# Placing four output-projection tiles in a row in a Mamba-2 layer between two MoE blocks

## Chip, core and metric

The kernel runs on one core of a Trainium2 chip. The metric is device time in microseconds for one execution; a lower one is better. The engines are TensorE (PE, matrix products; its weight loads are PEld), VectorE (DVE), ScalarE (ACT), GpSimd (POOL) and SyncE (SP, which issues the transfers here). Each runs its own instructions in order and waits for the others on semaphores.

## What is computed

Input is x, 2 sequences of 1024 tokens of 512 float32 values. The block is `x + 0.5 FFN(LN(x))`, then `x + Mamba2(LN(x))`, then the FFN step again. The FFN is a mixture of 8 experts, 2 per token, plus a shared one. The change lies in the Mamba-2 layer alone:

```python
proj = hidden_states @ W_in.T                 # z | x, B, C | dt
xBC  = silu(causal_conv4(xBC) + conv_b)       # 4 taps, one filter per channel
dt   = softplus(dt + dt_bias);  A = -exp(A_log)
Y_diag = einsum('bclhn,bcshn,bhcls,bcshp->bclhp', C_c, B_c, Lmat, x_dt)
states = einsum('bclhn,bhcl,bclhp->bchpn', B_c, decay_states, x_dt)   # scan over chunks
Y_off  = einsum('bclhn,bhcpn,bhcl->bclhp', C_c, prev_states, exp(A_cum))
g  = (Y_diag + Y_off + D * x) * silu(z)
gn = g * rsqrt(mean(g * g) + 1e-5) * norm_w
out = gn @ W_out.T                            # 4096 -> 512
```

There are 64 heads of 64 values (4096 inner channels) and 128 state values.

## The kernel before

`mamba_phase` handles one sequence (`k`) after the other. Inner channels are taken in 16 groups (`gi`, G = 16) of 256, that is 4 heads and two halves of 128 (`ct` = 0, 1). Tokens are taken in two blocks (`b` = 0, 1) of 512, each of 4 chunks or tiles of 128. One (`gi`, `b`) is a unit `U`, and each engine has one function `slot(k, gi, b)` for it, so there are 32 slots per sequence. Slots are called even where b = 0 and odd where b = 1. The first and the last slot have an order of their own, the first and the last group stand outside the loop, and the others run in a `Fori` loop.

Every float32 product is made as three products of a high and a low part: `project` (lines 2013 to 2015) makes one 128 x 512 bank of the input projection in 12 matmuls, and `project_out` (lines 2047 to 2049) one tile of 128 tokens of the output projection in 6.

A slot does three things at once. It finishes unit U (state steps, diagonal product, gate), it prepares the next unit (`project_x` into `p_proj`, convolution, silu, `project_z`, transposes `rows`), and it makes the output projection of the unit before (`gp`, `bp`). On PE the order is written by hand:

- `off(0)`, `start(0)`: the part of Y from the carried state, and the state that chunk 0 adds. Each `off(c)` needs the state after chunk c - 1 from DVE (`next_state`, line 1780), which needs POOL's `decayed` (line 1323).
- `project_x` of half 0, then `diag(0)` and `diag(1)`, the diagonal product.
- `off(1)`, `start(1)`, output tiles 0 and 1, `project_x` of half 1.
- `off(2)`, `start(2)`, output tiles 2 and 3.
- `off(3)`, `start(3)`, `project_z` of half 0, `rows` 0 (transposes, line 2063), `project_z` of half 1, `rows` 1.

An even slot prepares an odd block of the same group, and its convolution has for each of the three steps a small second instruction (the halo, line 1693) that takes in the last tokens of the block before. An odd slot has none, but ACT copies the halo (line 1436) ahead of its first tap.

On DVE, in `slot`: `conv(0, ...)` after ACT's first tap (line 1437), `carry_of(1)` (line 1767), `next_state(1)`, two `add_skip`, the additions of output tiles 0 and 1 (`add_out`, `accumulate`, line 1719), `conv(1, (1,))`, `carry_of(2)`, `next_state(2)`, `conv(1, (2, 3))`, the additions of tiles 2 and 3, `carry_of(3)` and so on to the gate. ACT has in a row: the tap of half 0, two sets of exponentials (lines 1499 and 1503) for chunks 0 and 1, the tap of half 1, those of chunks 2 and 3, a table load, the silu of both halves (line 1451), then silu of z and the squares.

Output tile t goes to bank `t % 2` of `p_out`, and DVE's `accumulate` adds it into `total`. The waits around it are in `project_out` and `accumulate`:

```python
# project_out, PE
if t >= 2 or not young:
    pe.wait_ge(s_acc, U * TPB + t - 1)
# accumulate, DVE
dve.wait_ge(s_pout, U * TPB + t + 1)
```

`young` is for the first unit that goes to the output projection, where no bank has been used.

Of the kernel before, what the change touches and what calls it, by code (L numbers as in the profile page):

```python
# [21 lines left out]
TPB = BLK // P  # L22
# [969 lines left out]
def mamba_phase(nc, phase, x, batches, w, spent):  # L992
# [17 lines left out]
    CPB = TPB  # L1010
# [8 lines left out]
    with ctx:  # L1019
# [110 lines left out]
        def layer_norm_of(k):  # L1130

            lns.x_tile = lambda t: x[:, k * T + t, :]
            banks = (p_y_flat, p_st[:, :]) if k == 0 else (p_proj[:, 0, :], p_proj[:, 1, :])
            lns.psum = lambda t: banks[t % 2].rearrange("p (k c) -> p k c", k=KT)
# [22 lines left out]
        def unit(k, gi, b):  # L1157

            u = gi * NB + b
            return u + k * UNITS, u + NB + k * CONVS  # L1160

        def carried(k, gi, b, c):

            return gi * (NB * CPB - 1) + (k * G * (NB * CPB - 1) + b * CPB + c)
# [511 lines left out]
        def _(dve):  # L1676
# [38 lines left out]
            def accumulate(U, b, t):  # L1715

                dve.wait_ge(s_pout, U * TPB + t + 1)
                tile = b * TPB + t
                dve.tensor_tensor(total[:, tile, :], p_out[:, t % 2, :], total[:, tile, :],  # L1719
                                  ALU.add).then_inc(s_acc, 1)  # L1720
# [32 lines left out]
            def slot(k, gi, b, first=False, second=False, last=False, group0=False, nearly=False):  # L1753
# [4 lines left out]
                gp, bp = (gi, 0) if b == 1 else (gi - 1, 1)  # L1758
# [23 lines left out]
                def add_skip(ct):  # L1782

                    dve.wait_ge(s_diag, U * 2 + 2)
                    dve.scalar_tensor_tensor(p_y[:, ct, :], xs[:, b, ct, :], skip[:, bass.ds(gi * CT + ct, 1)],
                                             p_y[:, ct, :], ALU.mult, ALU.add).then_inc(s_y, 1)
# [9 lines left out]
                def conv(ct, steps):  # L1796
                    if not last:
                        conv_x(k, gn, bn, ct, steps)

                def add_out(t):  # L1800
                    if not first:
                        accumulate(U - 1, bp, t)
# [31 lines left out]
                    add_out(0)  # L1834
                for ct in range(CT):
                    add_skip(ct)
                if not last:
                    for t in range(2):
                        add_out(t)
                conv(1, (1,))  # L1840
                carry_of(2)
                next_state(2)
# [4 lines left out]
                if more:  # L1847
                    add_out(1)
                if not last:
                    for t in range(2, CPB):  # L1850
                        add_out(t)
                next_stats(1)
                carry_of(3)
# [36 lines left out]
            for k in range(batches):  # L1890
# [105 lines left out]
                with dve.Fori(1, G - 1) as gi:  # L1996
                    slot(k, gi, 0)
                    slot(k, gi, 1)
# [9 lines left out]
        def _(pe):  # L2008
# [10 lines left out]
            def project_x(k, gi, b, ct, first=False):  # L2019
                U, V = unit(k, gi, b)  # L2020
                if first:
                    pe.wait_ge(s_conv, conv_end(k, -1, 1, ct))
                else:
                    pe.wait_ge(s_zs, U * CT - CT + ct + 1)
                if b == 0:
                    pe.wait_ge(s_split_x, (gi + (k * (G + 1) + 1)) * 4 + 2 * ct + 2)
                project(p_proj[:, ct, :], ct, b).then_inc(s_px, 1)
# [8 lines left out]
            def project_out(k, gi, b, tiles, young=False):  # L2036
                U, _ = unit(k, gi, b)
                for t in tiles:
                    if t == 0:
                        pe.wait_ge(s_glo, U * CT + CT)  # L2040
                        if b == 0:
                            pe.wait_ge(s_split_out, (gi + k * G) * 4 + 4)
                    if t >= 2 or not young:
                        pe.wait_ge(s_acc, U * TPB + t - 1)
                    c = slice(t * P, (t + 1) * P)
                    for ct in range(CT):
                        pe.matmul(p_out[:, t % 2, :], g_hi[:, ct, c], out_lo[:, ct, :], start=(ct == 0), stop=False)  # L2047
                        pe.matmul(p_out[:, t % 2, :], g_hi[:, ct, c], out_hi[:, ct, :], start=False, stop=False)  # L2048
                        last = pe.matmul(p_out[:, t % 2, :], g_lo[:, ct, c], out_hi[:, ct, :], start=False,  # L2049
                                         stop=(ct == CT - 1))  # L2050
                    last.then_inc(s_pout, 1)
# [29 lines left out]
            def slot(k, gi, b, first=False, second=False, last=False):  # L2081
                U, V = unit(k, gi, b)
                gn, bn = (gi, 1) if b == 0 else (gi + 1, 0)
                gp, bp = (gi, 0) if b == 1 else (gi - 1, 1)

                def off(c):

                    if (b, c) == (0, 0):
                        return
                    s = (b * CPB + c) * P  # L2090
                    pe.wait_ge(s_state, carried(k, gi, b, c))
                    if k > 0 or not (first and c == 1):
                        pe.wait_ge(s_car, carried(k, gi, b, c) - 1)
                    for ct in range(CT):
                        mm = pe.matmul(p_off[:, ct, :], state[:, 2 * ct:2 * ct + 2, :].rearrange("p h d -> p (h d)"),  # L2095
                                       bc[:, 1, s:s + P], start=True, stop=True)
                    if (b, c) == (NB - 1, CPB - 1):
                        mm.then_inc(s_st, 1)

                def start(c):  # L2100

                    if (b, c) == (NB - 1, CPB - 1):
                        return
                    if (b, c) == (0, 0) and not first:
                        pe.wait_ge(s_car, carried(k, gi, 0, 0))
                    if c % 2 == 0:
                        pe.wait_ge(s_xend, U * 2 + c // 2 + 1)
                    pe.matmul(p_st[:, 0:GC], b_rows[:, b * CPB + c, :],
                              xend[:, c, :, :].rearrange("p h d -> p (h d)"), start=True,
                              stop=True).then_inc(s_st, 1)  # L2110

                def diag(j):

                    pe.wait_ge(s_mix, U * CPB + 2 * j + 2)
                    pe.wait_ge(s_xdt, U * 2 + j + 1)
                    if j == 0 and not first:
                        pe.wait_ge(s_glo, U * CT)
                    for c in (2 * j, 2 * j + 1):
                        for h in range(GH):
                            rows_of = slice(h % 2 * HD, (h % 2 + 1) * HD)  # L2120
                            mm = pe.matmul(p_y[rows_of, h // 2, c * P:(c + 1) * P], xdt[:, c, h, :], mix[:, c, h, :],  # L2121
                                           start=True, stop=True)
                    mm.then_inc(s_diag, 1)

                def next_columns(*tiles):
                    if last and k + 1 < batches:
                        if tiles[0] == 0:
                            pe.wait_ge(s_zs, U * CT + CT)
                            layer_norm_of(k + 1)
                        lns.transposes(pe, k + 1, tiles)  # L2130

                off(0)
                start(0)
                if not last:
                    project_x(k, gn, bn, 0)
                diag(0)
                if not first:
                    diag(1)
                off(1)
                start(1)  # L2140
                if not (first or last):
                    project_out(k, gp, bp, range(2), second)
                if not last:
                    project_x(k, gn, bn, 1)
                else:
                    next_columns(0, 1)
                    project_out(k, gp, bp, (0,))
                off(2)
                start(2)
                if last:  # L2150
                    next_columns(2, 3)
                    project_out(k, gp, bp, (1,))
                if first:
                    diag(1)
                elif not last:
                    project_out(k, gp, bp, range(2, TPB))
                off(3)
                start(3)
                if last:
                    next_columns(4, 5)  # L2160
                    if k + 1 < batches:
                        dt_columns(k + 1, 0)
                    project_out(k, gp, bp, (2,))
                    next_columns(6, 7)
                    project_out(k, gp, bp, (3,))
                else:
                    project_z(k, gn, bn, 0)
                    rows(k, gn, bn, 0)
                    project_z(k, gn, bn, 1)
                    rows(k, gn, bn, 1)  # L2170
# [157 lines left out]
```

## Time and profile before

| | us |
|---|---|
| median of three runs | 2352.37 |
| lowest and highest | 2347.73 and 2355.15 |
| the profiled execution, its own time | 2347.73 |
| its span in the trace | 2345.9 |
| PE busy | 2155.4 (92%) |
| DVE, ACT, POOL busy | 1472.1, 1431.6, 1377.1 |
| mean granted clock of PE, of full speed | 0.965 |

The trace is of one execution, its times count from the start of the span. The first FFN fills about the first 360 us, the Mamba layer goes on to about 1985 us, with a switch from the first to the second sequence at about 1125 to 1260 us, and the second FFN follows. The page's part 2 cuts the span in 40 slices and has a digit of tenths for each engine in each:

```profile
PE   5799996799999999999888999999999997689997
DVE  6432267577777767676867676777777776742226
PEclk8999997999999999999988999999999998799999
```

A row of a timeline has start, duration, engine, line, operation, output and inputs, and in brackets for how long the engine was idle just before and what ended that.

### The profile page before, as it was taken

How to read it: one execution, taken by the hardware profiler on the slowest of the kernel's cores; microseconds unless marked ns; L12 is line 12 of the kernel's file. 1: busy time of each engine (PE TensorE's matmuls, PEld its weight loads, DVE VectorE, ACT ScalarE, POOL GpSimd, SP SyncE). 2: the span in 40 equal slices, each digit the busy share in tenths (PEclk: the TensorE clock that was granted, in tenths of full speed). 3: DMA queues.
4: the chain of work that ended last, by engine and by line, in shares of the span. 5: the costliest groups of instructions: out<-in, count | busy, mean ns of one | idle time of the engine just before them, and what ended most of it. 6: DMA issues, size and time to landing. Idle time of an engine off the chain costs nothing. (4 is left out here: it accounts for less than half of the span.)

```text
span 2345.9 us, 42980 instructions
## 1 busy us (share of the span) xinstructions
PE 2155.4 (92%) x11718; PEld 1738.1 (74%) x11718; DVE 1472.1 (63%) x2954; ACT 1431.6 (61%) x2961; POOL 1377.1 (59%) x1242
## 2 busy tenths in 40 slices
PE   5799996799999999999888999999999997689997
PEld 3687774588888888888666888888888886467776
DVE  6432267577777767676867676777777776742226
ACT  5133324777877777777657787778777773513332
POOL 2876341566666666667416667666666663387623
PEclk8999997999999999999988999999999998799999
DMA  9655351433334334333204333433333330266546
GB/s 343 245 180 174 114 165 42 122 113 94 94 103 112 98 90 110 109 103 88 76 28 122 98 94 103 112 94 94 105 109 101 88 114 10 102 236 188 166 127 198
DMA packets 204904, 285.32 MB, mean 122 GB/s; under 512 B 16288, under 2 KB 148458, under 8 KB 204816
## 3 DMA queue, kind: packets, MB, share of 16 engines
q1 hardware_dynamic: 185936, 219.18, 32.3%
q0 software_dynamic: 18880, 65.02, 9.0%
q8 instruction: 48, 0.79, 0.1%
q14 instruction: 40, 0.33, 0.0%
HBM read 225.43 MB, written 58.72 MB: 121 GB/s over the span
## 5 line engine op out<-in xcount | busy, mean ns | idle before, releaser
L1688 DVE SCALAR_TENSOR_TENSOR mamba_xs<-mamba_p_proj,mamba_taps,mamba_xs 128x511 f32<-128x511 f32 (+2 forms) x384 | 286.4, 746 | 355.5 <-ACT mamba_xs L1437 342.3
L2013 PE MATMUL mamba_p_proj<-mamba_xt_lo,mamba_in_hi 128*128 128x512 f32 x1056 | 444.1, 421 | 1.6 <-DVE mamba_bc L1688 1.2
L2015 PE MATMUL mamba_p_proj<-mamba_xt_hi,mamba_in_lo 128*128 128x512 f32 x1056 | 415.4, 393 | 0.0
L2014 PE MATMUL mamba_p_proj<-mamba_xt_hi,mamba_in_hi 128*128 128x512 f32 x1056 | 415.2, 393 | 0.0
L1316 POOL TENSOR_TENSOR mamba_mix<-mamba_mix,mamba_scores 128x512 f32<-128x512 f32 x256 | 327.7, 1295 | 72.5 <-ACT mamba_mix L1503 72.5
L1499 ACT ACTIVATE mamba_mix<-mamba_cum_l,mamba_cum_g 128x128 f32<-128x128 f32 x1024 | 324.6, 388 | 4.6 <-PE mamba_p_y L2121 1.0
L1310 POOL TENSOR_TENSOR mamba_xend<-mamba_xdt,mamba_to_end_g 128x512 f32<-128x512 f32 x128 | 134.1, 1048 | 310.3 <-DVE mamba_xdt L1748 253.0
L2015 PEld LDWEIGHTS mamba_p_proj<-mamba_xt_hi,mamba_in_lo 128*128 128x128 f32 x1056 | 200.2, 190 | 44.4
L660 DVE TENSOR_TENSOR ffn_h<-ffn_p_gu,ffn_sil 128x256 f32<-128x256 f32 x110 | 46.8, 426 | 296.3 <-ACT ffn_sil L545 296.0
L2013 PEld LDWEIGHTS mamba_p_proj<-mamba_xt_lo,mamba_in_hi 128*128 128x128 f32 x1056 | 201.2, 191 | 42.0 <-DVE mamba_bc L1688 2.0
L2047 PE MATMUL mamba_p_out<-mamba_out_lo,mamba_g_hi 128*128 128x512 f32 x512 | 227.1, 443 | 4.2 <-DVE mamba_g_lo L1712 3.1
L2014 PEld LDWEIGHTS mamba_p_proj<-mamba_xt_hi,mamba_in_hi 128*128 128x128 f32 x1056 | 201.0, 190 | 38.7
L545 ACT ACTIVATE ffn_sil<-ffn_p_gu 128x256 f32<-128x256 f32 x110 | 42.3, 385 | 295.7 <-PE ffn_p_gu L905 295.6
L1323 POOL TENSOR_TENSOR mamba_decayed<-mamba_state,mamba_exp_last_g 128x256 f32<-128x256 f32 x192 | 118.3, 616 | 150.4 <-DVE mamba_state L1780 148.1
L2048 PE MATMUL mamba_p_out<-mamba_out_hi,mamba_g_hi 128*128 128x512 f32 x512 | 203.0, 396 | 0.0
L2049 PE MATMUL mamba_p_out<-mamba_out_hi,mamba_g_lo 128*128 128x512 f32 x512 | 202.6, 396 | 0.0
L1437 ACT ACTIVATE mamba_xs<-mamba_p_proj,mamba_conv_bias,mamba_taps 128x512 f32<-128x512 f32 x128 | 99.4, 777 | 153.4 <-PE mamba_p_proj L2015 153.4
L1301 POOL TENSOR_TENSOR mamba_square_sum<-mamba_square_sum,mamba_zs 128x512 f32<-128x512 f32 x128 | 164.3, 1284 | 28.2 <-ACT mamba_zs L1468 19.0
L1719 DVE TENSOR_TENSOR mamba_total<-mamba_p_out,mamba_total 128x512 f32<-128x512 f32 x256 | 164.4, 680 | 8.8 <-PE mamba_p_out L2049 8.7
L1503 ACT ACTIVATE mamba_mix<-mamba_mix 128x512 f32<-128x512 f32 x256 | 162.0, 633 | 8.0
L2095 PE MATMUL mamba_p_st<-mamba_bc,mamba_state 128*128 128x128 f32 x896 | 144.5, 284 | 21.5 <-DVE mamba_state L1780 17.7
L2095 PEld LDWEIGHTS mamba_p_st<-mamba_bc,mamba_state 128*128 128x128 f32 x896 | 127.8, 192 | 44.4 <-DVE mamba_state L1780 19.1
(338 smaller groups left out, 5091.9 us busy)
## 6 DMA issues: line engine op xcount, KB each, us to landing
mamba_cum_l<-mamba_cum_rows SPq DMA_DIRECT2D x128, 512.0 KB, 5.6
mamba_rise<-mamba_exp_rows SPq DMA_DIRECT2D x256, 128.0 KB, 4.4
ffn_xs<-slots_in SPq DMA_DIRECT2D x78, 256.0 KB, 2.7
slots_out<-ffn_y SPq DMA_DIRECT2D x78, 256.0 KB, 2.4
mamba_raw_x<-in_t SPq DMA_DIRECT2D x34, 512.0 KB, 5.7
mamba_raw_z<-in_t SPq DMA_DIRECT2D x32, 512.0 KB, 6.4
mamba_raw_out<-out_t SPq DMA_DIRECT2D x32, 512.0 KB, 4.7
slots_out<-ffn_xs SPq DMA_DIRECT2D x1, 9984.0 KB, 42.4
```

The source lines that it names most:

```text
L1301: pool.tensor_tensor(square_sum[:, c], square_sum[:, c], zs[:, b, ct, :], ALU.add).then_inc(s_sqs, 1)
L1316: pool.tensor_tensor(mix[:, c, :, :], mix[:, c, :, :], scores[:, b * CPB + c, :].unsqueeze(1).broadcast_to([P, GH, P]), ALU.mult).then_inc ...
L1499: ins = act.activation(mix[:, c, h, :], cum_l[:, c // 2, h, c % 2 * P:(c % 2 + 1) * P], ACT.Relu, bias=cum_g[:, b * CPB + c, h:h + 1], sca ...
L1688: dve.scalar_tensor_tensor(dst[:, i:BLK], p_proj[:, ct, 0:BLK - i], tap[:, 0, j:j + 1], dst[:, i:BLK], ALU.mult, ALU.add).then_inc(s_conv, 1)
L1719: dve.tensor_tensor(total[:, tile, :], p_out[:, t % 2, :], total[:, tile, :], ALU.add).then_inc(s_acc, 1)
L2013: pe.matmul(bank, in_hi[:, piece, kk, :], xt_lo[:, kk, c], start=(kk == 0), stop=False)
L2014: pe.matmul(bank, in_hi[:, piece, kk, :], xt_hi[:, kk, c], start=False, stop=False)
L2015: last = pe.matmul(bank, in_lo[:, piece, kk, :], xt_hi[:, kk, c], start=False, stop=(kk == KT - 1))
L2047: pe.matmul(p_out[:, t % 2, :], g_hi[:, ct, c], out_lo[:, ct, :], start=(ct == 0), stop=False)
L2048: pe.matmul(p_out[:, t % 2, :], g_hi[:, ct, c], out_hi[:, ct, :], start=False, stop=False)
L2049: last = pe.matmul(p_out[:, t % 2, :], g_lo[:, ct, c], out_hi[:, ct, :], start=False, stop=(ct == CT - 1))
L2095: mm = pe.matmul(p_off[:, ct, :], state[:, 2 * ct:2 * ct + 2, :].rearrange("p h d -> p (h d)"), bc[:, 1, s:s + P], start=True, stop=True)
```

## The change

In a slot that is neither the first nor the last, all four output tiles are placed together behind `start(2)`. On DVE all four additions are placed together behind `conv(1, (2, 3))`. The waits and what is computed stay the same.

```diff
@@ DVE, slot @@
                 for ct in range(CT):
                     add_skip(ct)
-                if not last:
-                    for t in range(2):
-                        add_out(t)
                 conv(1, (1,))
                 carry_of(2)
                 next_state(2)
@@
                 if not last:
-                    for t in range(2, CPB):
+                    for t in range(CPB):
                         add_out(t)
@@ PE, slot @@
                 off(1)
                 start(1)
-                if not (first or last):
-                    project_out(k, gp, bp, range(2), second)
                 if not last:
                     project_x(k, gn, bn, 1)
@@
                 if first:
                     diag(1)
                 elif not last:
-                    project_out(k, gp, bp, range(2, TPB))
+                    project_out(k, gp, bp, range(TPB), second)
```

DVE, the second slot of a sequence, before. `mamba_total` is the addition of output tiles, `mamba_xs` from `mamba_p_proj` the convolution of half 1, 511 to 509 being its steps 1 to 3.

```order
L1785 SCALAR_TENSOR_TENSOR mamba_p_y<-mamba_xs,mamba_skip,mamba_p_y 128x512 x2
L1719 TENSOR_TENSOR mamba_total<-mamba_p_out,mamba_total 128x512 x2
L1688 SCALAR_TENSOR_TENSOR mamba_xs<-mamba_p_proj,mamba_taps,mamba_xs 128x511
L1767 TENSOR_TENSOR mamba_carry<-mamba_p_st,mamba_rise 128x2x128
L1780 TENSOR_TENSOR mamba_state<-mamba_p_st,mamba_decayed 128x256
L1688 SCALAR_TENSOR_TENSOR mamba_xs<-mamba_p_proj,mamba_taps,mamba_xs 128x510
L1688 SCALAR_TENSOR_TENSOR mamba_xs<-mamba_p_proj,mamba_taps,mamba_xs 128x509
L1719 TENSOR_TENSOR mamba_total<-mamba_p_out,mamba_total 128x512 x2
```

And the same place now:

```order
L1785 SCALAR_TENSOR_TENSOR mamba_p_y<-mamba_xs,mamba_skip,mamba_p_y 128x512 x2
L1688 SCALAR_TENSOR_TENSOR mamba_xs<-mamba_p_proj,mamba_taps,mamba_xs 128x511
L1767 TENSOR_TENSOR mamba_carry<-mamba_p_st,mamba_rise 128x2x128
L1780 TENSOR_TENSOR mamba_state<-mamba_p_st,mamba_decayed 128x256
L1688 SCALAR_TENSOR_TENSOR mamba_xs<-mamba_p_proj,mamba_taps,mamba_xs 128x510
L1688 SCALAR_TENSOR_TENSOR mamba_xs<-mamba_p_proj,mamba_taps,mamba_xs 128x509
L1719 TENSOR_TENSOR mamba_total<-mamba_p_out,mamba_total 128x512 x4
```

The first two additions stand behind the whole convolution, one carry and one state update.

PE, an even slot of the loop, before, from the state step of chunk 1 (`mamba_p_st` from `mamba_xend`) to output tile 0:

```order
L2095 MATMUL mamba_p_st<-mamba_bc,mamba_state 128x128 x2
L2108 MATMUL mamba_p_st<-mamba_xend,mamba_b_rows 128x256
L2040 ISA
L2044 ISA
L2047 MATMUL mamba_p_out<-mamba_out_lo,mamba_g_hi 128x512
```

And the same place now, where the projection of half 1 follows instead:

```order
L2092 MATMUL mamba_p_st<-mamba_bc,mamba_state 128x128 x2
L2105 MATMUL mamba_p_st<-mamba_xend,mamba_b_rows 128x256
L2010 MATMUL mamba_p_proj<-mamba_xt_lo,mamba_in_hi 128x512
L2011 MATMUL mamba_p_proj<-mamba_xt_hi,mamba_in_hi 128x512
L2012 MATMUL mamba_p_proj<-mamba_xt_hi,mamba_in_lo 128x512
```

The 12 matmuls of tiles 0 and 1 have gone behind the state step of chunk 2, directly ahead of those of tiles 2 and 3. Lines of the changed kernel are 3 lower here.

## Rows read from the trace of the kernel before

**Rows 1.** The page, busy time, share of the span and instructions of each engine.

```profile
PE 2155.4 (92%) x11718; PEld 1738.1 (74%) x11718; DVE 1472.1 (63%) x2954; ACT 1431.6 (61%) x2961; POOL 1377.1 (59%) x1242
```

**Rows 2.** Window 900-1000 us: length; PE, PEld, DVE, ACT, POOL busy; PEclk; DMA share; GB/s.

```profile
900.00:1000.00 100.00, 98.71 (x569) 81.29 (x568) 70.27 (x138) 74.93 (x158) 64.98 (x60) 1.00 0.37 102
```

**Rows 3.** Waits of PE, whole span: waiting for whom, us in total, times, longest.

```profile
PE mamba_p_tr L2063 <- ACT mamba_xs L1451: 20.7, 60, 1.1
```

**Rows 4.** Timeline of PE, an even slot: start, us, instruction, [idle before <- releaser].

```profile
899.71 0.58 PE L2047 MATMUL mamba_p_out<-mamba_out_lo,mamba_g_hi 128*128 128x512 f32 x1
...
902.68 0.39 PE L2013 MATMUL mamba_p_proj<-mamba_xt_lo,mamba_in_hi 128*128 128x512 f32 x1
...
905.41 0.60 PE L2095 MATMUL mamba_p_st<-mamba_bc,mamba_state 128*128 128x128 f32 x4
...
906.10 0.58 PE L2047 MATMUL mamba_p_out<-mamba_out_lo,mamba_g_hi 128*128 128x512 f32 x1
...
909.08 0.61 PE L2095 MATMUL mamba_p_st<-mamba_bc,mamba_state 128*128 128x128 f32 x4
...
912.48 0.39 PE L2015 MATMUL mamba_p_proj<-mamba_xt_hi,mamba_in_lo 128*128 128x512 f32 x1
913.23 0.66 PE L2063 MATMUL mamba_p_tr<-mamba_ident,mamba_xs 128*128 128x128 f32 x4 [0.36 <-ACT mamba_xs L1451]
913.64 0.48 PE L2013 MATMUL mamba_p_proj<-mamba_xt_lo,mamba_in_hi 128*128 128x512 f32 x1
```

**Rows 5.** Timeline of ACT, then of DVE, the same even slot.

```profile
901.58 0.64 ACT L1503 ACTIVATE mamba_mix<-mamba_mix 128x512 f32<-128x512 f32 x1
905.74 0.78 ACT L1437 ACTIVATE mamba_xs<-mamba_p_proj,mamba_conv_bias,mamba_taps 128x512 f32<-128x512 f32 x1 [3.52 <-PE mamba_p_proj L2015]
...
906.66 0.75 DVE L1688 SCALAR_TENSOR_TENSOR mamba_xs<-mamba_p_proj,mamba_taps,mamba_xs 128x511 f32<-128x511 f32 x1 [2.60 <-ACT mamba_xs L1437]
...
907.79 0.41 DVE L1780 TENSOR_TENSOR mamba_state<-mamba_p_st,mamba_decayed 128x256 f32<-128x256 f32 x1
...
910.08 1.27 DVE L1719 TENSOR_TENSOR mamba_total<-mamba_p_out,mamba_total 128x512 f32<-128x512 f32 x2
```

**Rows 6.** Timeline of PE, an odd slot.

```profile
929.02 0.60 PE L2095 MATMUL mamba_p_st<-mamba_bc,mamba_state 128*128 128x128 f32 x4
...
935.67 0.39 PE L2015 MATMUL mamba_p_proj<-mamba_xt_hi,mamba_in_lo 128*128 128x512 f32 x1
936.34 0.66 PE L2063 MATMUL mamba_p_tr<-mamba_ident,mamba_xs 128*128 128x128 f32 x4 [0.28 <-ACT mamba_xs L1451]
```

**Rows 7.** Timeline of ACT, then of DVE, the same odd slot.

```profile
924.91 0.63 ACT L1503 ACTIVATE mamba_mix<-mamba_mix 128x512 f32<-128x512 f32 x1
929.22 0.17 ACT L1436 ACTIVATE mamba_halo<-mamba_p_proj 128x3 f32<-128x3 f32 x1 [3.67 <-PE mamba_p_proj L2015]
...
933.20 1.28 DVE L1719 TENSOR_TENSOR mamba_total<-mamba_p_out,mamba_total 128x512 f32<-128x512 f32 x2
```

**Rows 8.** Timeline of PE, weight loads and DVE, the last unit.

```profile
1963.78 0.47 PE L2047 MATMUL mamba_p_out<-mamba_out_lo,mamba_g_hi 128*128 128x512 f32 x1 [1.11 <-issue]
...
1981.99 0.69 DVE L1719 TENSOR_TENSOR mamba_total<-mamba_p_out,mamba_total 128x512 f32<-128x512 f32 x1 [0.71 <-PE mamba_p_out L2049]
1982.80 1.96 PEld L2177 LDWEIGHTS mamba_p_out<-mamba_ones,mamba_square_sum 128*128 128x128 f32 x16 [1.28 <-issue]
```

**Rows 9.** Timeline of Pool, the even slot.

```profile
901.63 0.61 POOL L1323 TENSOR_TENSOR mamba_decayed<-mamba_state,mamba_exp_last_g 128x256 f32<-128x256 f32 x1 [2.43 <-DVE mamba_state L1780]
```

**Rows 10.** Timeline of PE between the batches: two stops.

```profile
1149.31 0.66 PE L2063 MATMUL mamba_p_tr<-mamba_ident,mamba_xs 128*128 128x128 f32 x4 [1.96 <-DVE mamba_xdt L1748]
...
1157.58 0.63 PE L154 MATMUL mamba_p_proj<-mamba_ident,mamba_xs 128*128 128x128 f32 x4 [3.21 <-DVE mamba_xs L131]
```

**Rows 11.** Windows behind these two stops, columns as in rows 2.

```profile
1150.00:1154.00 4.00, 3.78 (x44) 3.02 (x42) 2.19 (x6) 3.96 (x8) 1.99 (x3) 1.00 0.00 0
1158.00:1162.00 4.00, 3.31 (x12) 2.64 (x11) 4.00 (x7) 1.20 (x2) 3.86 (x5) 0.57 0.00 0
```

## The prediction

> **What bounds the kernel now.** I read the page's busy shares first, then the table of windows, then TensorE's (PE's) waits, then two slots instruction by instruction. PE is busy 92% of the span, the next engine 63% [rows 1]. A 100 us window inside the loop has PE busy 98.71 us at a granted clock of 1.00, VectorE (DVE) 70 and ScalarE (ACT) 75 [rows 2]. So in the loop every microsecond in which PE stands still is a microsecond of the kernel, and the others have about a quarter to spare. PE waits there for one thing: the transposes of the next block (line 2063) wait for ACT's silu of xs, 60 times, 20.7 us in all, once a slot [rows 3]. The list has no entry in the loop for the output projection (line 2047) waiting for a bank, that is for DVE's addition into `total` (line 1719): today the drain is free.
>
> A slot takes some 23 us. An even slot (b = 0) is in rows 4 and 5, an odd one (b = 1) in rows 6 and 7. The "issue" of a stretch of matmuls is from its first start to the start of what follows, since their shown ends overlap: a matmul shown as 0.39 us starts every 0.23 us (twelve in 2.73 us, 902.68 to 905.41) [rows 4].
>
> **What the change does, engine by engine.** Nothing is added or removed: no matmul, no DVE instruction, no DMA. In 60 slots (per batch the 32 less the first and the last) output tiles 0 and 1 move behind the second half of the x projection and the state step of chunk 2, so that four tiles stand in a row; the additions that drain them move on DVE behind the convolution of the second half. Tiles alternate over two banks, so tile 2 needs the addition of tile 0 done, tile 3 that of tile 1. Before, the x projection lay between.
>
> *Even slot, PE.* Tiles 0 and 1 take 902.68 - 899.71 = 2.97 us, the x projection 2.73 [rows 4]. The first matmul after a state step is shown as 0.58 us where the others have 0.39; these 0.19 us go to the projection now. So the projection ends 2.97 - 0.19 = 2.78 us earlier, at 902.63 for 905.41. State step of chunk 2: 906.10 - 905.41 = 0.69, so tile 0 starts at 903.32. Two tiles take 2.98 us (906.10 to 909.08), so tile 2 could start at 906.30.
>
> *Even slot, DVE.* When is tile 0's addition done? ACT's first tap waits for the projection and starts 0.33 us after its issue ends, at 905.74. DVE's convolution starts when the tap is there (906.66), and from then on DVE has no gap: step 1 and its halo, carry, state, steps 2 and 3 and their halos, additions from 910.08 on [rows 5]. Every link of this chain hangs on the projection's end and moves with it, so the first addition starts at 910.08 - 2.78 = 907.30. It takes 0.69 us [rows 8] and ends at 907.99, which is 1.69 us after PE is ready for tile 2. I add 0.12 us from an addition's end to PE's next weight load (1981.99 + 0.69 = 1982.68, then 1982.80), and 0.08 us because a matmul behind a stop is shown as 0.47 us, not 0.39 (1963.78) [rows 8]. New wait: 1.69 + 0.12 + 0.08 = 1.89 us. Tile 3 doesn't wait: tile 1's addition ends near 908.6, tile 3 starts near 909.6.
>
> *Even slot, what is won.* The chain to the silu (tap, exponentials 2 and 3, table load, silu) also starts 2.78 us earlier, and PE comes later, so the old wait before the transposes goes. It costs more than its shown 0.36: the last matmul of the z projection starts at 912.48, so the transposes could start at 912.71 and start at 913.23 [rows 4], 0.52 us, and 0.08 for the restart as above. Won 0.60. Net 1.89 - 0.60 = +1.29 us.
>
> *Odd slot.* The same sum. The projection ends at 929.02 - 2.78 = 926.24, tile 0 starts 0.69 later at 926.93, tile 2 could start 2.98 later at 929.91 [rows 6]. There are no halo steps here, so the addition starts at 933.20 - 2.78 = 930.42 and ends at 931.11 [rows 7]: 1.20 + 0.12 + 0.08 = 1.40. Won: transposes at 936.34 where 935.67 + 0.23 = 935.90 was possible [rows 6], 0.44 + 0.08 = 0.52. Net +0.88 us.
>
> *Covers of what I cost at nothing.* ACT's tap stands behind exponentials 0 and 1 in its queue; these end at 901.58 + 0.64 = 902.22 and 924.91 + 0.63 = 925.54, and the tap now wants to start at 905.74 - 2.78 = 902.96, or the odd slot's halo copy at 929.22 - 2.78 = 926.44 [rows 5, 7]: margins of 0.74 and 0.90 us. If that cover went, each 0.1 us beyond it would cost 60 x 0.1 = 6 us. Pool's `decayed` for the state of chunk 2 is ready at 902.24 [rows 9] and wanted at 907.79 - 2.78 = 905.01 [rows 5]; the odd slot is like it. SP issues nothing in another place, and the `rise` rows for the moved carry go out a slot ahead. The last chunk's state step stays behind tile 3, and the last two additions still end within a microsecond of PE's last tile. The even slot ahead of the second batch, where DVE is full of statistics and PE already waits 1.96 us for xdt [rows 10], may hide its new wait: at most 2 us, once.
>
> **Sum.** 30 x 1.29 + 30 x 0.88 = 38.7 + 26.4 = 65.1 us. The profiled execution took 2347.73 us (span 2345.9), so 2412.8. It was the fastest of three; on the median, 2352.37, it would be 2417.5. I take 2415.
>
> **Bounds.** Lower end: no time for signal and restart in the new wait, 30 x (1.69 - 0.60 + 1.20 - 0.52) = 53 us, or 2401. Upper end: the whole new wait and nothing won at the transposes, 30 x (1.89 + 1.40) = 99 us, 2446 to 2450. I stay near the lower one, since the silu chain moves by 2.78 us where 0.6 would do.
>
> **A rule of the skill.** The drain of one tile (0.69 us) would fit behind the 1.39 us of the next; what doesn't fit is its place in DVE's queue, behind the convolution [rows 5, 8]. The Trainium skill, Perfetto Trace Analysis, section Matmuls, wants independent groups to rotate through different banks so that the evacuation of one overlaps the next group's matmuls; the kernel does rotate, over two, and by that alone nothing would be lost and the sum would be that of rival 2.
>
> **Rivals.**
> 1. *The clock falls.* PE now stands still 60 times for 1.2 to 1.8 us. If each stop were followed by four microseconds like those at 1158 to 1162, granted 0.57 [rows 11], 0.43 x 4 = 1.7 us would be lost each time, 103 us beside the 65: 2515 to 2520. For it: those came behind a stop of 3.21 us. Against it: behind the stop of 1.96 us that ended at 1149.31 the clock was 1.00 [rows 10, 11], and mine are shorter. The Trainium skill, TensorE: Matmul & The Clock Gate, section A second HAM failure mode, tells of a kernel whose cycling through PSUM banks made the engine idle often enough for its clock to go up and down; the row of 1.96 us doesn't bear that out for one stop, and no row here shows sixty. Chance 0.05.
> 2. *The drain keeps up, and the kernel is faster.* If tile 0's addition were done when PE asks for the bank, only the gain at the transposes would be left: 30 x (0.60 + 0.52) = 34 us, 2314 to 2318. It decides at an addition that ends by 906.30: the 4.34 us from tap to addition would have to be 2.66 or less. For it: DVE idles 2.60 us just before this convolution [rows 5]. Against: that idle time is ended by ACT's tap, which is itself in the chain, and what follows has no gap. Chance 0.05.
> 3. *A draw.* The new wait would have to be as small as the old one, with a chain shorter by about 1.1 us in each slot: 2345 to 2355. Against it the same argument. Chance 0.02.
> 4. *ACT loses its margin.* If exponentials 0 and 1 end later against PE than now by more than 0.74 us, tap, convolution and addition slip as well. A slip of 0.5 us beyond it in each slot adds 30 us: 2445. For it: the margins are small. Against: ACT's work ahead of them is tied to PE by the z and x projections, whose distances don't change. Chance 0.05.
>
> **Numbers.** The forecast has the remaining 0.83. A change of this kernel can be told from none at about 0.3%, 7 us. Faster 0.05, same 0.02, slower 0.93. The range for 8 times in 10 goes from 2398, a little under the lower end, to 2443, most of the way to the upper end; the clock, the draw, the gain and half of rival 4 are left out.
>
> **What would show it.** In the profile after, PE's waits list the output projection waiting for DVE's `total` about 60 times, shown as some 1.65 us in even and 1.16 us in odd slots (a matmul's shown end runs 0.16 us past its issue, and the restart isn't in it), 84 us in all; the 60 waits of the transposes are gone; ACT's idle time before the second tap falls from 3.52 to about 0.7 us; PE's share of a loop window falls from 98.7 to some 94 at a clock of 1.00; a pair of slots takes 2.17 us longer. I am wrong if the wait sits elsewhere (the tap behind the exponentials, the state of chunk 2), if the old wait remains beside the new one, or if the clock falls below 1.00 in the loop.

## The result, and the profile after

| | before | after |
|---|---|---|
| median time, us (4 runs each) | 2352.12 (2347.73 to 2355.15) | 2458.97 (2457.31 to 2462.36) |
| ratio (95%) | 1 | 1.0458 [1.0437, 1.0478] |
| idle time of PE at the output projection | no entry | 92.0 us, 60 times |
| idle time of PE at the transposes | 20.7 us, 60 times | 1.9 us, twice |
| odd slot, us | 22.65 | 23.6 |
| even slot, us | 23.6 | 25.3 to 25.4 (11 of 30) or 26.9 to 27.2 (19 of 30) |

The kernel is slower, by 107 us; 65 were predicted, and 2458.97 lies 16 us above the end of the range. The cause of the slowdown is the predicted one. Its size is not: two terms were wrong, one of them put at nothing and left to a rival with a chance of 0.05.

The profiled execution of after took 2474.68 us, 16 us more than the median of the timed ones. From PE's first matmul of the Mamba loop to its last are 1735.9 us in it and 1624.9 in the profiled execution of before, 111 more. The rest of the difference lies outside the loop. So I read the loop alone from it, by slots.

PE's waits, two rows of the page of after (idle us in all, count, longest one); they answer to [rows 3]:

```profile
PE mamba_p_out L2044 <- DVE mamba_total L1719: 92.0, 60, 2.3
PE mamba_p_tr L2060 <- ACT mamba_xs L1451: 1.9, 2, 1.1
```

The new wait is where it was predicted and as often; 84 us were predicted for the 92.0. The old one is gone but for two.

The windows of after (length, busy us of PE, PEld, DVE, ACT and POOL with their counts, granted clock, DMA share, GB/s): 100 us of the loop, as in [rows 2], and two stretches of two microseconds, each beginning 1.9 us behind the restart from a stop in an even slot:

```profile
900.00:1000.00 100.00, 93.41 (x533) 76.19 (x532) 67.98 (x128) 71.62 (x152) 61.03 (x58) 0.98 0.34 95
...
903.90:905.90 2.00, 2.00 (x13) 1.72 (x12) 1.24 (x2) 0.14 (x1) 0.00 (x0) 1.00 0.72 148
952.90:954.90 2.00, 2.00 (x6) 1.59 (x5) 0.69 (x1) 0.05 (x1) 0.00 (x0) 0.50 0.76 160
```

PE's share is 93.4% (94 was predicted), but the clock is 0.98, not 1.00. The last two rows say why. In the first PE works at 2.4 GHz; the two tiles behind the stop are over at 904.96, and the state step and the projection behind it have begun before the window ends. In the second PE works at 1.2 GHz and is still in the two tiles. The timeline of PE, after, shows the start and the end of the fast pair, then the slow one:

```profile
902.05 0.50 PE L2044 MATMUL mamba_p_out<-mamba_out_lo,mamba_g_hi 128*128 128x512 f32 x1 [1.94 <-DVE mamba_total L1719]
...
904.96 0.60 PE L2092 MATMUL mamba_p_st<-mamba_bc,mamba_state 128*128 128x128 f32 x4
...
945.19 0.60 PE L2092 MATMUL mamba_p_st<-mamba_bc,mamba_state 128*128 128x128 f32 x4
...
950.97 0.50 PE L2044 MATMUL mamba_p_out<-mamba_out_lo,mamba_g_hi 128*128 128x512 f32 x1 [1.95 <-DVE mamba_total L1719]
951.31 0.40 PE L2045 MATMUL mamba_p_out<-mamba_out_hi,mamba_g_hi 128*128 128x512 f32 x1
...
953.35 0.63 PE L2045 MATMUL mamba_p_out<-mamba_out_hi,mamba_g_hi 128*128 128x512 f32 x1
953.77 0.63 PE L2046 MATMUL mamba_p_out<-mamba_out_hi,mamba_g_lo 128*128 128x512 f32 x1
...
955.42 0.61 PE L2092 MATMUL mamba_p_st<-mamba_bc,mamba_state 128*128 128x128 f32 x4
```

In brackets stands the idle time and what ended it. The matmul behind the stop starts at 950.97, the next ones every 0.23 us, and from 952.07 on every 0.43. Tiles 2 and 3 take 955.42 - 950.97 = 4.45 us. In the fast pair they take 904.96 - 902.05 = 2.91. Over the loop, "tail" being the time of these two tiles:

| stops of after | idle shown, us | tails over 3.2 us | the others |
|---|---|---|---|
| 30 in odd slots | 1.09, two of 0.8 | none | 2.90 to 2.91 |
| 30 in even slots | 1.94 to 2.09, one of 1.45, one of 2.30 | 19: seven of 4.08 to 4.24, twelve of 4.43 to 4.46 | 2.90 to 2.91 |

In these two tiles the clock costs 7 x 1.24 + 12 x 1.55 = 27 us. That is not all of it. In the seven slots with the shorter long tail the low clock begins later and runs on into the state step behind the tiles, which takes 0.66 to 0.83 us there for 0.44 elsewhere; in this one 856.46 - 855.72 = 0.74:

```profile
851.55 0.50 PE L2044 MATMUL mamba_p_out<-mamba_out_lo,mamba_g_hi 128*128 128x512 f32 x1 [1.95 <-DVE mamba_total L1719]
...
855.72 0.91 PE L2092 MATMUL mamba_p_st<-mamba_bc,mamba_state 128*128 128x128 f32 x4
856.46 0.60 PE L2105 MATMUL mamba_p_st<-mamba_xend,mamba_b_rows 128*128 128x256 f32 x2
```

Whole slots, from one diagonal product to the next, show the full price. In the first sequence the even ones take 25.32 us where the clock holds and 26.87 to 26.92 where it falls, in the second, but for one slot of each kind, 25.43 and 26.96 to 27.03. So a fall costs some 1.56 us, and 19 of them 30 us.

Why is the stop longer in the even slot than in the odd one by 0.9 us, where 0.5 was predicted? The timeline of ACT, DVE and POOL, after, the same even slot:

```profile
943.97 1.40 DVE L1785 SCALAR_TENSOR_TENSOR mamba_p_y<-mamba_xs,mamba_skip,mamba_p_y 128x512 f32<-128x512 f32 x2
...
945.53 0.78 ACT L1437 ACTIVATE mamba_xs<-mamba_p_proj,mamba_conv_bias,mamba_taps 128x512 f32<-128x512 f32 x1 [0.77 <-DVE mamba_p_y L1785]
...
947.12 0.21 DVE L1693 SCALAR_TENSOR_TENSOR mamba_xs<-mamba_halo,mamba_taps,mamba_xs 128x1 f32<-128x1 f32 x1
...
948.46 0.60 POOL L1323 TENSOR_TENSOR mamba_decayed<-mamba_state,mamba_exp_last_g 128x256 f32<-128x256 f32 x1
948.57 0.52 DVE L1693 SCALAR_TENSOR_TENSOR mamba_xs<-mamba_halo,mamba_taps,mamba_xs 128x2 f32<-128x2 f32 x1
...
949.03 1.26 POOL L1264 TENSOR_TENSOR mamba_in_lo<-mamba_raw_x,mamba_in_hi 128x512 fp32r<-128x512 f32 x1
949.67 0.64 DVE L1693 SCALAR_TENSOR_TENSOR mamba_xs<-mamba_halo,mamba_taps,mamba_xs 128x3 f32<-128x3 f32 x1
950.24 1.27 DVE L1719 TENSOR_TENSOR mamba_total<-mamba_p_out,mamba_total 128x512 f32<-128x512 f32 x2
```

First the tap. Its idle time is 0.77 us where [rows 5] had 3.52 and 0.7 was predicted. The releaser named is DVE, yet the tap starts 0.34 us after PE's next state step (945.19), as it did before (905.74 against 905.41): the projection's end can still be what starts it, as the wait is for more than one thing. But the DVE instruction named, the second `add_skip`, ends at 943.97 + 1.40 = 945.37, 0.16 us ahead of the tap. The prediction had no term for this cover, and hardly any of it is left.

Then the halo steps (line 1693), which add 1, 2 or 3 columns. One takes 0.21 us, the others 0.52 and 0.64, and these end when Pool's running instruction ends: 948.57 + 0.52 = 949.09 against 948.46 + 0.60 = 949.06, and 949.67 + 0.64 = 950.31 against 949.03 + 1.26 = 950.29. From tap to first addition are 950.24 - 945.53 = 4.71 us (4.80 in the second sequence); [rows 5] had 4.34. The even slot of before had this:

```profile
908.78 0.21 DVE L1693 SCALAR_TENSOR_TENSOR mamba_xs<-mamba_halo,mamba_taps,mamba_xs 128x2 f32<-128x2 f32 x1
...
908.86 1.28 POOL L1264 TENSOR_TENSOR mamba_in_lo<-mamba_raw_x,mamba_in_hi 128x512 fp32r<-128x512 f32 x1
...
909.67 0.49 DVE L1693 SCALAR_TENSOR_TENSOR mamba_xs<-mamba_halo,mamba_taps,mamba_xs 128x3 f32<-128x3 f32 x1
```

Pool was idle from 905.99 to 908.29, steps of 1 and 2 columns took 0.21 us at 907.33 and 908.78, and one was held: 0.49 us, to 910.16, with Pool's instruction ending at 910.14. Between 480 and 1100 us, 27 of 84 halo steps of before are longer than 0.26 us, and 38 of 78 of after; all 65 end within 0.06 us of the end of a Pool instruction, and none of the 97 short ones lies inside one. That is a coincidence in time so far; the experiment with the halo step's operand tests it.

### The profile page after: what moved, and what is told of

It reads as the page before. It is cut to its first block and busy times, and to the rows that moved or that the text cites. A ratio compares the mean times of both kernels' runs of the same rounds, so it can differ in the third digit from the quotient of the medians.

```text
span 2472.8 us, 42980 instructions
## 1 busy us (share of the span) xinstructions
PE 2208.7 (89%) x11718; PEld 1764.7 (71%) x11718; DVE 1504.0 (61%) x2954; ACT 1432.4 (58%) x2961; POOL 1373.4 (56%) x1242
## 5 line engine op out<-in xcount | busy, mean ns | idle before, releaser
L2010 PE MATMUL mamba_p_proj<-mamba_xt_lo,mamba_in_hi 128*128 128x512 f32 x1056 | 457.8, 434 | 1.7 <-DVE mamba_bc L1688 1.2
L2044 PE MATMUL mamba_p_out<-mamba_out_lo,mamba_g_hi 128*128 128x512 f32 x512 | 234.1, 457 | 96.2 <-DVE mamba_total L1719 92.0
L1719 DVE TENSOR_TENSOR mamba_total<-mamba_p_out,mamba_total 128x512 f32<-128x512 f32 x256 | 170.5, 685 | 149.6 <-PE mamba_p_out L2046 149.6
L1457 ACT ACTIVATE mamba_zs<-mamba_p_proj 128x512 f32<-128x512 f32 x128 | 76.5, 598 | 313.7 <-PE mamba_p_proj L2012 313.7
L2045 PE MATMUL mamba_p_out<-mamba_out_hi,mamba_g_hi 128*128 128x512 f32 x512 | 214.4, 419 | 0.0
L2046 PE MATMUL mamba_p_out<-mamba_out_hi,mamba_g_lo 128*128 128x512 f32 x512 | 214.1, 418 | 0.0
L2044 PEld LDWEIGHTS mamba_p_out<-mamba_out_lo,mamba_g_hi 128*128 128x128 f32 x512 | 102.3, 200 | 144.3 <-DVE mamba_total L1719 118.3
```

The source lines that it names most:

```text
L2010: pe.matmul(bank, in_hi[:, piece, kk, :], xt_lo[:, kk, c], start=(kk == 0), stop=False)
```

## The experiments

Theory P is the prediction's mechanism: PE's stop is DVE's addition of tile 0, late because it stands behind the convolution. Two additions to it explain most of what is missing: C, behind some of the long stops the clock falls (30 us); H, halo steps are held by Pool (some 12 us). The rivals are in the expectations. Eight kernels ran; each is compared with runs of the kernel before on the same chip. Edits are against the kernel after.

### The two halves of the change apart

The PE half alone keeps four tiles in a row on PE and puts the additions of tiles 0 and 1 back where they were on DVE:

```diff
                     add_skip(ct)
+                if not last:
+                    for t in range(2):
+                        add_out(t)
                 conv(1, (1,))
...
-                    for t in range(CPB):
+                    for t in range(2, CPB):
                         add_out(t)
```

> Only the half of the change on TensorE: four output tiles in a row behind the state step of chunk 2, while VectorE keeps its order of before (the additions of tiles 0 and 1 ahead of the convolution of half 1). My theory: the stop at tile 2 comes only from the addition's place behind the convolution in VectorE's queue. Then tile 0's addition runs as soon as tile 0 is there, tile 2 finds its bank free (906.30 against about 906.0 in the even slot of before), no stop at the output projection remains, the silu wait of 0.60 and 0.52 us a slot is won, and the kernel is faster than before by about 34 us: 2318 us, ratio 0.985. Rival: four tiles in a row on two banks stop PE by themselves, whatever VectorE's order: then stops of 1 us or more remain in each slot and the time is above 2352.

Measured: 2330.92 us, ratio 0.9924 [0.9908, 0.9941]. PE doesn't stop at the output projection. Slots take 23.1 and 22.5 us. The window of this kernel:

```profile
900.00:1000.00 100.00, 99.95 (x574) 82.66 (x573) 72.13 (x141) 78.21 (x163) 66.64 (x62) 1.00 0.40 106
```

The gain is 18 us (0.0076 x 2350), not the 34 that I expected: of 0.60 and 0.52 us a slot, 0.5 and 0.15 arrive.

The DVE half alone leaves PE as before and moves the additions of tiles 0 and 1 behind the convolution, as in after, so that tile 2 waits for them behind a projection:

```diff
                 start(1)
+                if not (first or last):
+                    project_out(k, gp, bp, range(2), second)
                 if not last:
                     project_x(k, gn, bn, 1)
...
-                    project_out(k, gp, bp, range(TPB), second)
+                    project_out(k, gp, bp, range(2, TPB))
```

> Only the half of the change on VectorE: all four additions behind the convolution of half 1, while TensorE keeps its order of before. By my theory tile 2 now asks for its bank at 906.10 (even) and 929.71 (odd) and the addition of tile 0 ends at 910.77 to 911.1 and 933.9: stops of about 4.9 and 4.3 us, less the silu wait that they hide: 30 x 4.3 + 30 x 3.8 = 243 us, and behind so long a stop the clock falls in every slot, 1.5 to 3 us each, so 2690 to 2780 us in all. The rival, by which the output tiles in a row on TensorE are what costs, expects little change: 2350 to 2400 us.

Measured: 2699.3 us, ratio 1.1486 [1.1463, 1.1509]. PE's waits, its timeline and its window:

```profile
PE mamba_p_out L2044 <- DVE mamba_total L1719: 246.5, 60, 4.4
```

```profile
910.48 0.79 PE L2044 MATMUL mamba_p_out<-mamba_out_lo,mamba_g_hi 128*128 128x512 f32 x1 [4.36 <-DVE mamba_total L1719]
```

```profile
900.00:1000.00 100.00, 83.53 (x435) 67.85 (x434) 56.83 (x108) 62.47 (x133) 55.38 (x51) 0.90 0.28 77
```

What follows: the loss belongs to the additions' place in DVE's queue, not to four tiles in a row. The stops are 4.36 and 3.88 us here, and behind each of the 60 the tail is long.

### The additions moved only half as far

Four tiles in a row as in after; the additions of tiles 0 and 1 stand between step 1 and steps 2 and 3 of the convolution, so they are reached while PE works on the next tile:

```diff
                 next_state(2)
                 if last and not more: add_out(1)
+                if not last:
+                    for t in range(2):
+                        add_out(t)
                 conv(1, (2, 3))
...
-                    for t in range(CPB):
+                    for t in range(2, CPB):
                         add_out(t)
```

> The changed kernel with one edit: VectorE adds tiles 0 and 1 just ahead of convolution steps 2 and 3 of half 1, no longer behind them. My theory: tile 0's addition ends near 906.0 in the times of the even slot of before, tile 2 starts unhindered at 906.30, and the silu chain has 2.8 us to spare where the later steps 2 and 3 take 1.5 of them: no stop at the output projection, none at the transposes, about 2318 us like the half on TensorE alone. Rival: the later convolution brings the silu wait back: 2345 to 2355 us.

Measured: 2321.04 us (2319.4 to 2325.83), ratio 0.9882 [0.9865, 0.9898]: the fastest kernel of the study, 1.2% faster than before. Its window, then DVE's timeline:

```profile
900.00:1000.00 100.00, 100.00 (x578) 83.12 (x577) 77.06 (x143) 78.00 (x162) 66.70 (x62) 1.00 0.40 105
```

```profile
900.64 0.68 DVE L1719 TENSOR_TENSOR mamba_total<-mamba_p_out,mamba_total 128x512 f32<-128x512 f32 x1
901.80 0.69 DVE L1719 TENSOR_TENSOR mamba_total<-mamba_p_out,mamba_total 128x512 f32<-128x512 f32 x1 [0.47 <-PE mamba_p_out L2049]
...
903.06 1.29 DVE L1693 SCALAR_TENSOR_TENSOR mamba_xs<-mamba_halo,mamba_taps,mamba_xs 128x2 f32<-128x2 f32 x1
```

PE is busy without a gap. The second addition waits 0.47 us for PE's tile, where in after PE waits for DVE. A halo step is held for over a microsecond behind it, and nothing is lost, since nobody waits for steps 2 and 3 in haste. The gain of 28 us (0.0118 x 2350) is near the 34 of rival 2: what the change wins at the transposes is real, once the drain keeps up. Its slots take 22.24 and 23.09 us, for 22.66 and 23.60 before: 0.42 and 0.51 of the 0.52 and 0.60 predicted. Against the PE half alone it is 10 us better. Of these, 30 x 0.27 = 8 us lie in that kernel's odd slots (22.51 us), where the last transposes and the start(0) behind them take longer. The additions of that kernel stand ahead of step 1, wait for PE's tiles and hold up the convolution; that this is what makes start(0) late is read from the order and not tested.

### Fillers for the stop

Is it the stop itself behind which the clock falls? Unused matmuls of 512 columns run ahead of tile 2's wait, in even slots; they shorten the stop and not the chain of DVE, so by P alone they change nothing. The edit with five; the others have two and one:

```diff
+                    for _ in range(5 if t == 2 and fill else 0):
+                        pe.matmul(p_tr[:, :], g_hi[:, 0, 0:P], out_hi[:, 0, :], start=True, stop=True)
                     if t >= 2 or not young:
                         pe.wait_ge(s_acc, U * TPB + t - 1)
...
-                    project_out(k, gp, bp, range(TPB), second)
+                    project_out(k, gp, bp, range(TPB), second, fill=b == 0)
```

> The changed kernel with five more matmuls (128x512, into the transposes' bank, which nobody reads then; their result isn't used) between output tiles 1 and 2 in even slots, so that TensorE works for 1.15 of the 1.95 us that it stood still there. When tile 2 may start is set by VectorE and stays. Theory of the clock: in 20 of 30 even slots the extra 1.2 to 1.55 us behind the stop are TensorE at the lower clock because of the stop; with a stop of 0.8 us the clock holds, all even slots take 25.3 us, 20 x 1.5 = 30 us are saved: 2429 us. Rival: the tiles behind the stop are slow from something else (traffic on the banks or the memory by VectorE, Pool or transfers): nothing is saved, 2455 to 2465 us.

> As the run with five matmuls in the stop of even slots, but two of them: TensorE stands still 1.49 us instead of 1.95. If the clock follows the length of the stop, few or none of the 30 even slots are slow: 2430 to 2440 us, even slots of 25.3 us. If any stop over about 1.1 us costs the same, two of three even slots stay at 26.9 us and the time at 2455 to 2460.

> The same with one matmul: a stop of 1.72 us. By the theory of the clock the number of slow even slots lies between those of the changed kernel (20 of 30) and of the run with two matmuls; 2430 to 2459 us.

(The expectations speak of 20 slow slots in after; it has 19.)

| kernel | ratio (95%) | even stop, median (longest), us | long tails, of 30 |
|---|---|---|---|
| after | 1.0458 [1.0437, 1.0478] | 1.97 (2.30) | 19 |
| one filler | 1.0399 [1.0378, 1.042] | 1.73 (2.06) | 10 |
| two fillers | 1.036 [1.034, 1.0381] | 1.50 (1.83) | 1 |
| five fillers | 1.0358 [1.0341, 1.0376] | 0.82 (1.15) | 0 |

PE's timeline with five fillers, an even slot:

```profile
933.14 1.33 PE L2041 MATMUL mamba_p_tr<-mamba_out_hi,mamba_g_hi 128*128 128x512 f32 x5
935.29 0.50 PE L2046 MATMUL mamba_p_out<-mamba_out_lo,mamba_g_hi 128*128 128x512 f32 x1 [0.81 <-DVE mamba_total L1719]
...
938.18 0.61 PE L2094 MATMUL mamba_p_st<-mamba_bc,mamba_state 128*128 128x128 f32 x4
```

Doing more work in the stop makes the kernel faster, by (0.0458 - 0.0358) x 2350 = 24 us with five fillers, and the even slots take 25.3 us in the first sequence and 25.4 in the second, just as those of after in which the clock held. From two fillers to five nothing more comes, since with two there is only one long tail left, behind the longest of its stops (1.83 us); the ten with one filler are all behind stops of 1.83 to 2.06 us, all in the second sequence, where the stops are 0.1 us longer. That shows C, and prices it at 24 us, give or take 6 by the intervals of the two ratios, against the 30 from the slots of one execution. What is left, 84 us, is P with H.

### The halo step's operand

In the convolution of half 1 the halo steps read their first operand from the projection's bank in place of the halo in SBUF. The first three tokens of those blocks so get other values; instructions, shapes and counts stay.

```diff
-dve.scalar_tensor_tensor(dst[:, 0:i], halo[:, ct, HALO - i:HALO], tap..., 
+edge = p_proj[:, ct, 0:i] if ct == 1 else halo[:, ct, HALO - i:HALO]
+dve.scalar_tensor_tensor(dst[:, 0:i], edge, tap..., 
```

> The changed kernel, but in half 1 the three small halo steps of the convolution read their one to three columns from the projection's bank instead of the halo tile in SBUF, so the first three tokens of those blocks get other values. Question: why is the chain from ACT's tap to tile 0's addition 4.71 us in even slots of the changed kernel and 4.34 before? Theory: a halo step that has all its operands in SBUF ends only when Pool's running instruction ends (the changed kernel's 0.52 and 0.64 us, for 0.21), and the change has moved two of them into Pool's busy stretch. With a PSUM operand they should take about 0.2 us each whatever Pool does, the stop in even slots falls from 1.95 to 1.2 to 1.6 us, and with it the clock falls less often: 2410 to 2440 us. Rival: the small steps wait for something in VectorE or for the writes ahead of them, and stay at 0.5 and 0.6 us: 2455 to 2465 us.

Measured: 2404.9 us, ratio 1.0238 [1.0221, 1.0255]. Groups of the page (busy us, mean ns), then the timeline:

```profile
L1694 DVE SCALAR_TENSOR_TENSOR mamba_xs<-mamba_p_proj,mamba_taps,mamba_xs 128x3 f32<-128x3 f32 x32 | 6.8, 211 | 0.0
```

```profile
927.47 0.62 POOL L1323 TENSOR_TENSOR mamba_decayed<-mamba_state,mamba_exp_last_g 128x256 f32<-128x256 f32 x1
927.59 0.21 DVE L1694 SCALAR_TENSOR_TENSOR mamba_xs<-mamba_p_proj,mamba_taps,mamba_xs 128x2 f32<-128x2 f32 x1
...
929.34 0.50 PE L2045 MATMUL mamba_p_out<-mamba_out_lo,mamba_g_hi 128*128 128x512 f32 x1 [1.29 <-DVE mamba_total L1720]
```

The step at 927.59 starts and ends while Pool's instruction runs, and takes 0.21 us; with the halo in SBUF the same step took 0.52 beside the same instruction. Of the 96 steps with the new operand 71 lie inside an instruction of Pool, and none takes over 0.22 us. From tap (924.55) to first addition (928.60) are 4.05 us instead of 4.71, the even stop is 1.29, even slots take 24.66 us (24.68 in the second sequence), and no tail is long. This shows H. All held steps of half 1 together cost 15 x (25.32 - 24.66) + 15 x (25.43 - 24.68) = 21 us, those that before had too among them. With the 30 us of the clock that makes 51; the gain over after is (0.0458 - 0.0238) x 2350 = 52 us. The remaining loss, 56 us, is P with nothing added to it.

The Trainium skill, SBUF — State Buffer, section SBUF: two separate sides, says that DVE and GpSimd share a port pair, which is locked for a whole instruction and not divided, and that a DVE instruction with two inputs in SBUF meets it against a GpSimd one that reads SBUF. The rows agree: held steps end with Pool's instruction, and one operand in PSUM frees them.

### A longer stop in the odd slots

All odd stops of after are 1.09 us with no long tail. Is it their length, or something in the odd slot? Two unused DVE copies ahead of steps 2 and 3 lengthen them:

```diff
+                if b == 1 and not last:
+                    dve.tensor_scalar(soft_m[:, 1:T * HEADS], p_proj[:, 1, 1:BLK], 1.0, None, ALU.mult)
+                    dve.tensor_scalar(p_tr[:, 1:256], p_proj[:, 1, 1:256], 1.0, None, ALU.mult)
                 conv(1, (2, 3))
```

> The changed kernel with two more VectorE instructions ahead of convolution steps 2 and 3 of odd slots alone (copies of 511 and 255 columns out of the projection's bank, their results aren't used), some 0.95 us, which makes the stop in odd slots 2.0 to 2.1 us instead of 1.09. Theory of the clock: what matters is the stop and not which slot it is in, so part of the odd slots now also lose 1.2 to 1.6 us more than the stop's own 0.95: 30 x 0.95 = 29 us and 10 to 45 us for the clock, 2500 to 2535 us. Rival (something else in even slots makes their tiles slow): odd slots lengthen by 0.95 us and no more, 2488 us.

Measured: 2509.13 us, ratio 1.0679 [1.0655, 1.0702]. PE's waits and its timeline, an odd slot:

```profile
PE mamba_p_out L2047 <- DVE mamba_total L1719: 120.1, 60, 2.3
```

```profile
935.58 0.50 PE L2047 MATMUL mamba_p_out<-mamba_out_lo,mamba_g_hi 128*128 128x512 f32 x1 [2.02 <-DVE mamba_total L1719]
```

Odd stops of 2.02 us have long tails in 24 of 30 cases, so it is no property of the even slot. But the even stops of the same kernel, 1.94 to 2.10 us but for two, have them in 9 of 30, where after had 19 with stops as long. Length alone doesn't decide it. In after, of two stops with the same 1.95 us one can have it and the next even slot's not. What decides it is open.

## Why the prediction was wrong

- *The bound is PE, and a stop of PE is a microsecond of the kernel.* Right. The new waits stand where they were predicted, 60 of them, and the loop grew by them.
- *The reason is the place of tile 0's addition behind the convolution.* Right, and shown by the halves: only with the additions behind the convolution is there a loss, and with them in its middle the same PE order gains 1.2%.
- *Odd slot, +0.88.* Measured +0.92. The middle version, which has no stop, parts the two terms: the new wait cost 23.58 - 22.24 = 1.34 us, for 1.40 predicted, and 0.42 was won, for 0.52. The two misses nearly cancel, and 1 us is left in 30 slots.
- *Even slot, +1.29.* Failed in size: +1.71 where the clock held, +1.81 in the second sequence. The step that failed is "every link of this chain hangs on the projection's end and moves with it". The links did, but their lengths were not their own. The chain moved 2.78 us earlier on DVE and not on Pool, so its halo steps met other Pool instructions, and 4.34 us became 4.71. The trace of before already had the sign: halo steps of 0.21 and of 0.49 us for the same handful of columns in one slot. I took the sum and didn't ask why a step of three columns took more than one of two. The new wait cost 25.32 - 23.09 = 2.23 us, and 2.33 in the second sequence, for 1.89; won were 0.51 for 0.60. That is 14 us more in 30 slots than predicted, 12 of them from the new wait.
- *The clock holds.* Failed. Rival 1 was set at 0.05 on the strength of one stop, the 1.96 us that ended at 1149.31, with a clock of 1.00 behind it [rows 10, 11]. After has 28 stops of 1.94 to 2.09 us, and 18 of these have the low clock behind them. One such row could not carry 0.95. Its price was also put wrong: rival 1 took all 60 stops at 1.7 us. Measured were some 1.56 us, 19 times: 30 us, or 24 by the fillers. The step that failed is to put this term at nothing. The section of the Trainium skill that I set aside there, TensorE: Matmul & The Clock Gate, A second HAM failure mode, tells of just this, a clock going up and down with short idle times between groups of matmuls, and the runs bear it out.
- *Won at the transposes, 0.60 and 0.52.* Right in kind: two waits of the 60 are left, and the middle version gains 28 of 34 us. The terms were some 0.1 us too large in each slot. In the middle version the stretch from output tile 0 to the end of tile 3 takes 0.04 us more than the same pieces did before, and the projection of half 0 another 0.04; why, no run shows.
- *ACT keeps its margin.* Right: the tap starts 0.34 us behind the projection, where it was 0.33. But it now also starts only 0.16 us behind the end of DVE's `add_skip`, a cover that the prediction didn't name.

The sum: 65 predicted + 30 clock + 14 even slots + 1 odd slots = 110, and the 60 slots of the two profiled executions differ by 110. The medians of the timed ones differ by 107. Without the clock and with halo steps that don't wait, the kernel with the halo's operand in PSUM lost 56 us. The prediction's 65 took 4.34 us for the chain, with one held halo step in it, where that kernel has 4.05; and 65 - 30 x 0.29 = 56.

Open: why of two stops of equal length one has the low clock behind it and the other not; and why the PE half alone stays 10 us behind the best version: where 8 of them lie is seen, their cause is not tested.

## What to carry to other kernels

When matmuls are put closer together, move the additions that free their banks with them: ask for each bank where its drain stands in the queue of the engine that drains it, not only how long it takes. Here one order on PE gave +4.6%, -0.8% and -1.2%, by the place of two additions alone. Price a clock by many stops, never by one row in which it held, and give a stop that recurs in every slot a rival with a real chance. And when a chain moves against another engine, look at its short steps: one whose duration varies in the trace before is waiting for something, and will wait differently in its new place.

## What I had not expected of the hardware

- Behind the even stops of after (median 1.97 us) TensorE's clock fell to 1.2 GHz in 19 of 30 cases, with a median of 1.73 us in 10 of 30, of 1.50 in 1 of 30; with medians of 1.29, 1.09 and 0.82 us in none of 30 each. Stops of 3.58 to 4.39 us had it in 60 of 60. In the kernel with both stops near 2 us it was 24 and 9 of 30. In after these stops come once in some 50 us, with one of 1.09 us between them and PE busy otherwise.
- A fall costs little at a time, some 1.56 us: in the slot shown the matmuls slow down 1.1 us after the restart, and the two tiles take 4.1 to 4.5 us for 2.9. Work that nobody needs, put into the stop, made the kernel 24 us faster.
- A DVE instruction on two columns took 0.21 us, or 0.52, or 1.29, by what Pool was doing, and 0.21 again with one operand in PSUM.
